# Gate and routing spread over the last attention steps of a decoder block with a mixture of experts

**Profile.** How to read it: one execution, slowest core, us unless ns; L and a number is a source line. 1 busy time by engine, 2 the same in 40 slices (tenths; PEclk the granted TensorE clock), 3 DMA queues, 4 the chain that set the end, 5 groups by cost and what they waited for, 6 DMA issues and landing times.

```text
span 594.4 us, 33984 instructions
## 1 busy us (share of the span) xinstructions
PE 465.0 (78%) x14356; PEld 377.6 (64%) x14356; DVE 446.8 (75%) x1211; ACT 277.1 (47%) x498; POOL 188.1 (32%) x274
## 2 busy tenths in 40 slices
PE   2288887999987899999999999986664205999950
PEld 1156655776765788888888888865563204777740
DVE  5756868888876689999988888854566553998963
ACT  1124344455443455565567767753441103777730
POOL 1711211221221122222211221100258781667650
PEclk9998999999999899999999999995765555999995
DMA  8912222222223244443343334320000101222219
GB/s 272 347 50 79 75 62 78 79 79 86 81 85 119 61 125 137 135 124 115 107 119 116 98 103 122 115 76 3 2 24 31 54 30 38 69 72 69 69 45 282
DMA packets 86873, 56.91 MB, mean 96 GB/s; under 512 B 6704, under 2 KB 84272, under 8 KB 86560
## 3 DMA queue, kind: packets, MB, share of 16 engines
q1 hardware_dynamic: 84256, 47.24, 27.4%
q0 software_dynamic: 2272, 4.67, 2.3%
q10 hardware_dynamic: 288, 4.19, 1.7%
HBM read 14.64 MB, written 16.28 MB: 52 GB/s over the span
## 4 chain that ended last, share of the span: by engine, by line
PE 50%; DVE 11%; DMA 10%; issue 10%; POOL 9%; SPq 5%; ACT 4%; POOLq 0%; ACTq 0%; DVEq 0%
PE psum L901 9%; PE psum L950 9%; PE psum L964 8%; POOL slots L416 7%; DMA apart<-split 6%; PE psum L1022 5%; PE psum L908 4%; PE psum L986 3%; SPq L324 3%; PE psum L1029 2%; PE psum L995 2%; PE psum L1015 2%; DVE split L620 2%; DMA xs<-slots 2%; PE psum L1142 2%
## 5 line engine op out<-in xcount | busy, mean ns | idle before, releaser
L451 ACT ACTIVATE probT<-psum 128x1024 f32<-128x1024 f32 x96 | 98.2, 1023 | 140.0 <-PE psum L950 139.4
L608 DVE TENSOR_REDUCE mrow<-psum 128x16 bf16<-128x1024 f32 x96 | 117.0, 1219 | 23.9 <-PE psum L901 23.2
L901 PEld LDWEIGHTS psum<-apart 32*64 32x64 f16 x6144 | 52.7, 107 | 43.5 <-issue 27.2
L901 PE MATMUL psum<-apart 32*64 32x64 f16 x6144 | 74.0, 199 | 6.8 <-issue 3.7
L950 PE MATMUL psum<-own,mrow 64*64 64x64 bf16 x3072 | 70.0, 196 | 8.9 <-issue 8.9
L382 POOL TENSOR_TENSOR veps<-mom,eps 128x2 f32<-128x2 f32 x48 | 15.3, 320 | 176.8 <-DVE mom L652 176.7
L950 PEld LDWEIGHTS psum<-own,mrow 64*64 64x64 bf16 x3072 | 58.3, 109 | 14.0 <-issue 9.8
L964 PE MATMUL psum<-probT,vb 128*18 128x64 f32 x3072 | 64.1, 224 | 2.1 <-issue 1.6
L1022 PE MATMUL psum<-seen,wqkv_now 128*128 128x256 f32 x192 | 53.6, 404 | 6.9 <-ACT seen L503 6.9
L395 POOL TENSOR_TENSOR x<-x,rows 128x256 f32<-128x256 f32 (+1 forms) x32 | 23.5, 733 | 111.2 <-DVE xn L694 109.2
L964 PEld LDWEIGHTS psum<-probT,vb 128*18 128x18 f32 x3072 | 46.6, 99 | 7.0 <-issue 2.4
(11 more groups left out here) (135 smaller groups left out, 1008.5 us busy)
## 6 DMA issues: line engine op xcount, KB each, us to landing
apart<-split SPq DMA_DIRECT2D x192, 128.0 KB
slots<-zero SPq DMA_DIRECT2D x48, 193.5 KB
w<-in_w ACTq DMA_DIRECT2D x2, 2048.0 KB, 13.3
xs<-slots SPq DMA_DIRECT2D x39, 64.5 KB
seen<-in_ctx SPq DMA_DIRECT2D x16, 128.0 KB, 2.4
y<-results SPq DMA_DIRECT2D x4, 512.0 KB, 6.2
out_x<-y SPq DMA_DIRECT2D x4, 512.0 KB, 4.9
results<-ys,result_row POOLq DMA_INDIRECT x39
```

Source lines behind the costliest of these rows:

```text
L451: nc.scalar.activation(probT[:, t, :], kq_ps, ACT.Exp, scale=SCALE / QK_SCALE ** 2).then_inc(a_exp, 1)
L608: nc.vector.tensor_reduce(mrow[:, t, :], qk_ps.rearrange("p (h s) -> p h s", h=HEADS), AX.X, ALU.max).then_inc(d_max, 1)
L901: last = mm(ps[64 * b:64 * b + 64, at:at + SEQ], apart[of, par, s, which, tok(t, b)], apart[of, par, s, 1 - which, tok(t, b)], start=first ...
```

**Timings so far.**

| what | measured |
|---|---|
| time, median of three | 595.43 us (593.95 to 596.39) |
| profiled execution | 596.62 us, span 594.4 us |
| busy: TensorE, VectorE, ScalarE, GpSimd | 465.0, 446.8, 277.1, 188.1 us |
| chain that ended last, by engine | PE 50%, DVE 11%, DMA 10%, issue 10%, POOL 9% |
| of it, POOL slots L416 | 7% |
| indirect DMAs of L416 on POOL | 32, 41.7 us, mean 1302 ns |
| most of them, and the pause to the next | 0.96 and 0.30 us |
| moments of one group on DVE (L723, L726) | 1.63 and 0.64 us |
| z of one group on DVE, eight tiles (L733) | 2.14 us |
| wait of DVE for rstd ahead of L733, groups 0 to 3 | 2.03, 2.03, 2.02, 2.85 us |
| wait of DVE for counts ahead of L763, groups 0 and 1 | 2.23, 1.58 us |

**Reference program.**

```python
x = x + attn(layernorm(x), ...)                     # rotary, alibi
x = x + xattn(layernorm(x), ctx_1024, ...)
def ffn(x, ...):
    x = x + msa(layernorm(x, ln1_w, ln1_b), w_qkv, w_proj)
    xf = layernorm(x, ln2_w, ln2_b)
    logits = xf @ gate_w + gate_b
    one_hot = jax.nn.one_hot(jnp.argmax(logits, -1), 8)
    h = gelu(jnp.einsum('td,edh->teh', xf, w1))
    y = jnp.einsum('teh,ehd->ted', h, w2)
    return x + jnp.einsum('te,ted->td', one_hot, y)
```

**Change tried.** On VectorE the moments of groups 0 and 1 come at k = 1 and those of group 2 at k = 2; norms, choices and slots each come a step or more behind what they need. The first slots are found at k = 5, behind the moments of group 3. TensorE has the transposes as a function of their own, a step ahead of the logits, and the counts of a group a step behind its logits. ScalarE follows with its copies of the transposes. GpSimd computes the rstd of all four groups ahead of the first scatter. The small part of w2 moves behind the tables of the experts, in front of that of w1, and both, and x+y, are done in eight pieces instead of one.

```diff
@@ GpSimd
             pipeline(pool, step, lambda k: None)
-            for g in range(GROUPS - 1):
+            for g in range(GROUPS):
                 gate_rstd(g)
             pool.wait_ge(zeroed, 16 * LAYERS * UNITS)
-            scatter(0)
-            gate_rstd(GROUPS - 1)
-            for g in range(1, GROUPS):
+            for g in range(GROUPS):
                 scatter(g)
@@ ScalarE
             def drained(k):
-                for g in ((), (), (), (0,), (1,), (2, 3))[k]:
+                for g in ((), (), (0,), (1,), (2,), (3,))[k]:
                     gate_zT(g)
@@ VectorE
             def small_part(w, hi, lo, k):
+
                 dve.wait_ge(w_hi, k)
-                nc.vector.scalar_tensor_tensor(out=lo, in0=w, scalar=W_SCALE, in1=hi, op0=ALU.mult,
-                                               op1=ALU.subtract).then_inc(w_lo, 1)
+                n = w.shape[1] // 8
+                for piece in (slice(i * n, (i + 1) * n) for i in range(8)):
+                    last = nc.vector.scalar_tensor_tensor(out=lo[:, piece], in0=w[:, piece], scalar=W_SCALE,
+                                                          in1=hi[:, piece], op0=ALU.mult, op1=ALU.subtract)
+                last.then_inc(w_lo, 1)
 
             def drained(k):
-                if k == 2:
+                if k == 1:
                     gate_moments(0)
+                    gate_moments(1)
+                elif k == 2:
                     gate_norm(0)
+                    gate_moments(2)
                 elif k == 3:
-                    gate_moments(1)
                     gate_norm(1)
+                elif k == 4:
                     choose(0)
-                    find_slots(0)
-                elif k == 4:
-                    gate_moments(2)
                     gate_norm(2)
-                    choose(1)
-                    find_slots(1)
                 elif k == 5:
                     gate_moments(3)
-                    small_part(w2[:, :].rearrange("p (b d) -> p b d", d=DIM), w2_hi, w2_lo, 1)
+                    find_slots(0)
+                    choose(1)
                     gate_norm(3)
+                    find_slots(1)
                     choose(2)
                     find_slots(2)
                     choose(3)
@@ VectorE, behind the tables
+            small_part(w2[:, :].rearrange("p (b d) -> p b d", d=DIM), w2_hi, w2_lo, 1)
             small_part(w1[:, :], w1_hi, w1_lo, 2)
 
-            nc.vector.tensor_tensor(x[:, :, :], x[:, :, :], y[:, :, :], ALU.add).then_inc(xy_sum, 1)
+            for g in range(8):
+                part = slice(g * GT // 2, (g + 1) * GT // 2)
+                last = nc.vector.tensor_tensor(x[:, part, :], x[:, part, :], y[:, part, :], ALU.add)
+            last.then_inc(xy_sum, 1)
@@ TensorE
-            def gate_logits(g):
+            def gate_transposes(g):
 
                 pe.wait_ge(r_z, g + 1)
...
                     last.then_inc(r_zT, 1)
+
+            def gate_logits(g):
 
                 if g == 0:
                     pe.wait_ge(a_exp, 2 * LAYERS * UNITS)
...
             def drained(k):
 
-                for part, g in ((), (), (), ((gate_logits, 0), (count, 0)), ((gate_logits, 1), (count, 1)),
-                                ((gate_logits, 2), (count, 2), (gate_logits, 3), (count, 3)))[k]:
+                for part, g in ((), (), ((gate_transposes, 0),), ((gate_logits, 0), (gate_transposes, 1)),
+                                ((count, 0), (gate_logits, 1), (gate_transposes, 2)),
+                                ((count, 1), (gate_logits, 2), (gate_transposes, 3), (count, 2), (gate_logits, 3), (count, 3)))[k]:
                     part(g)
```

**Predicted.** The prediction took GpSimd's 32 scatters to set the end behind the attention. It put 7.7 us (pieces) + 2.2 (rstd) - 5.5 (later start) at 4.4 us saved and predicted 591.0 us, between 586.5 and 595.0.

**After the run.** The kernel now needs 1.3% less time.

The changed kernel takes 587.89 us against 595.91 us before it, each the median of four executions. The ratio is 0.9866, with a 95% interval of 0.9825 to 0.9907: 8.0 us less, between 5.5 and 10.4 us. The ratio leaves out the slowest of the four executions of the changed kernel (594.73 us); with it the means of all executions differ by 6.8 us. The profiled execution took 586.43 us, its span is 584.4 us.

What follows compares the result with a forecast made beforehand.

Steps and rivals of the forecast that it cites:

- The slow scatters lie under whole operations: On GpSimd, three slow scatters, some 10.2 us above the rest, lie under VectorE's three whole-array operations of 4.4 us.
- Pieces still cost 2.5 us: On GpSimd's scatters, the three arrays in eight pieces of some 0.55 us should still cost about 2.5 us.
- 7.7 were put down: On GpSimd's scatters, the saving expected from cutting the three arrays into eight pieces: 7.7 us.
- The feared outcome: Back-to-back pieces hold GpSimd as long as whole operations did; about 598.7 us, no chance of its own given.
- The first scatter 5.5 us later: On GpSimd, the first scatter starts at about 443.5 us instead of 437.98: 5.5 us lost.
- the rstd of group 3 worth 2.2 us: On GpSimd, the rstd of group 3 leaves the midst of the scatters, saving 2.2 us more.
- GpSimd sets the end: Behind the attention, GpSimd's 32 scatters, 53 us, set the end; the experts start only when the last has landed.
- a net loss (2.2 us less 5.5): The new order: 2.2 us saved as the rstd leaves the scatters, 5.5 us lost by their later start.
- The experts' part, forecast as unchanged: Behind the last scatter, the experts' part of the kernel was expected to stay unchanged.

Runs made afterwards that it cites:

- pieces alone: The kernel before with the three arrays in eight pieces, its order of gate and routing kept: 590.90 us, ratio 0.9946.
- order alone: The changed kernel with its order kept, but the small parts of w2 and w1 and x+y each in one operation again: 596.66 us, ratio 1.0041.

**Why the prediction was right in its direction and short in its size.**

- **The main cause.** The kernel gained because VectorE's three operations of 4.4 us no longer hold GpSimd's scatters. With the new order but the three arrays whole, the kernel took 596.66 us, three scatters of 4.55, 4.03 and 4.03 us among the rest; with the same order and eight pieces it took 587.89 us (each against some 595 us before). In ratios to the kernel before, 1.0041 and 0.9866: 10 us lie in the pieces, with some 3 us to either side by the two intervals; in the traces the experts' first matmul came 7.8 us sooner with them. The pieces pay in full only with the new order beside them: alone they gained 3.2 us.
- **The slow scatters lie under whole operations: right.** In the kernel before the scatter that starts at 447.08 us takes 5.06 us and ends 0.83 us behind VectorE's operation of 446.92 to 451.31 us; the one at 480.62 ends 0.82 us behind x+y. With two pieces of 2.2 us, five of the six scatters under them took 1.90 us and the first 2.42 us, each with a pause of 0.30 us: one scatter for each piece, and 592.24 us for the kernel. The Trainium skill, page "SBUF — State Buffer", section "Who interferes with whom", says that a VectorE instruction with two SBUF inputs contends with a GpSimd instruction that reads SBUF, and its section "Summary: rules for kernel authors" that the second to issue is blocked until the first is done. The trace agrees where VectorE's operation came first, with 0.83 us left to do behind the release; where a scatter had begun first (at 475.03 us, 0.04 us ahead), the operation was not held and took 4.42 us against 4.39. The first of these sections also tells of a probe in which a `tensor_tensor` did not stall a DMA. Here x+y, a `tensor_tensor`, stretched a scatter from 0.96 to 4.03 us, and for these scatters the measurement decides. A scatter takes its row numbers from SBUF, which may be the read that is held; no run parts that from the rest.
- **Pieces still cost 2.5 us: this term was too large.** Over 32 times 1.26 us the scatters lost 0.7 us in all; under the pieces one took 1.42 us and the rest 0.96. So 9.7 us were saved here where 7.7 were put down. The feared outcome, that pieces in a row hold GpSimd as long as one operation, did not come.
- **The first scatter 5.5 us later, the rstd of group 3 worth 2.2 us: right.** Ahead of that rstd and behind it, the scatters before the change lie 2.2 us apart (452.14 to 454.32 us), and after it no pause is over 0.31 us. Counted from the fourth-last row maximum of the attention, the first scatter came 47.9 us behind instead of 42.4. 9.7 and 2.2 less 5.5 are 6.4 us, and the last scatter ended 6.3 us sooner. The experts' first matmul came 6.05 us sooner.
- **"GpSimd sets the end": true only by some 0.9 us, and this step was incomplete.** A second path runs from VectorE's tables through TensorE's loading of 39 weight columns into registers, about 19.5 us. In the kernel before, the last row of that work starts at 494.2 us, and with the pieces alone the first matmul followed that row by some 0.15 us; the scatters released the experts at 495.25 us. With the pieces alone the scatters ended 8.7 us sooner behind the row maximum, but the kernel gained only 3.2 us by its ratio (590.90 us): TensorE stood for 4.96 us with the first rows in place. With the loads cut from 39 to 13 beside it, the experts' first matmul came 4.2 us behind the last scatter instead of 9.2, and the time fell to 583.52 us. The cut leaves 26 tiles with fixed columns, and so without the weights of their own experts; that shortens the experts too, by some 2 us here and 3.4 us when it was made in the kernel before. No run parts the loads from the register arithmetic behind them; by the rows with the pieces alone, three loads of 13 numbers are 7.9 us and the arithmetic for 39 numbers 11.2 us.
- **The new order was counted as a net loss (2.2 us less 5.5).** It starts the scatters later, but it also has the tables done 10.2 us sooner (69.1 instead of 79.3 us behind that maximum), and that moves the second path out of the way: its last row starts at 481.1 us, and the scatters release the experts at 485.98. So neither half makes the gain alone: order alone +0.41%, pieces alone -0.54%, both -1.34%. That the gain of the pieces reached the end was luck as far as the prediction goes, which had no second path.
- **The rest of the 8 us.** The traces explain 6.05 us up to the experts. The experts' part, forecast as unchanged, took 98.4 us from their first matmul to the end instead of 99.2. The spans differ by 10, because the profiled execution after the change was already 3.2 us early ahead of the first changed operation; with kernels that share that code this point varied from 391.2 to 395.6 us, so it is not put down to the change. 6.05 us lie within the measured interval of 5.5 to 10.4 us; where the rest of the 8 us comes from isn't shown.

**What to carry to other kernels.**

Long two-input operations of VectorE under a row of indirect DMAs of GpSimd are cheap to cut: what counted here is the length of one operation against the time from one DMA to the next, 0.63 us against 1.26. Operations of 2.2 us were too long still; no run lies between. Before a saving on a busy engine is counted in full, look for the path that ends next: here one ended 0.9 us behind the other, and it showed neither in busy time nor in the chain until the first path was shortened, but only as rows of TensorE's queue. A reorder that delays one path can still pay, by clearing the other.

**What was not expected of the hardware.**

- The pieces fell into step with the scatters: 24 pieces took 15.1 us (461.61 to 476.75), 0.63 us each, and two of them are the 1.26 us of a scatter with its pause. In x+y they take 0.74 and 0.68 us by turns and start 0.66 and 0.60 us apart. Whole, the three arrays take 13.2 us. VectorE paid 1.9 us, and had 10.6 us idle behind. Most of that price is not the scatters' doing: among the experts an operation of the same kind and size takes as long, 0.69 us (start 490.57 us, the next operation 0.61 us behind), with GpSimd idle from 481.45 to 493.41 us.
- Bringing 39 numbers from SBUF into TensorE's registers took some 19 us. With the pieces alone, three loads of 13 numbers are 1.45, 3.30 and 3.11 us, and the register work behind them 0.29 us a number; why the first load is the shortest, no run shows. In SyncE's queue a load of one number is 0.27 us at the median and 0.48 us the first time. All this counts in no engine's busy time; with 13 numbers the wait went away.
- Scattering the first group 8.3 us sooner moved the last scatter by 3.5 us only, as the next group's slots weren't ready (GpSimd idle for 3.58 us), and the time by less than the runs can tell.
